# DLRM tower: two of four table look-ups as one rounded matmul per field and chunk, joined by VectorE, two items sooner

## The chip, the cores and the metric

One Trainium2 chip, all 8 of its cores. Each core computes 256 rows of the batch of 2048 and needs nothing from the others. The metric is the device time of the slowest core in microseconds: 144.75 us as the median of 3 runs (144.55 to 145.71). Cores 0 to 3 are one die, cores 4 to 7 the other.

## What is computed

For each batch row, 32 embeddings of 64 floats are fetched from 32 tables by id (14 tables have 1000 rows, 9 have 1250, the others 12500 or 125000). For each of the 496 pairs of fields r < c a bilinear form of the two embeddings with a 64x64 matrix of its own gives one number. The 496 numbers and 16 dense inputs pass through a network of 512, 256 and 1 outputs:

```
e = stack([tbl_f[ids[:, f]] for f in range(32)], axis=1)      # 2048 x 32 x 64
z = einsum('bni,oni,bno->bn', e[:, row], kernel, e[:, col])   # 496 pairs row < col
h = concatenate([z, dense_ctx], axis=1)                       # 512
h = maximum(h @ W_top1 + b_top1, 0)
h = maximum(h @ W_top2 + b_top2, 0)
y = h @ W_top3
```

All inputs and outputs are float32.

## The kernel before, in words

**Phases.** The 32 fields are taken in 16 phases of two. A phase brings its two embeddings, transposed, into `e_t[:, p]`: 64 partitions for each field, 256 batch columns. Twelve phases gather rows by indirect DMA (line 267, on POOL), TensorE transposes them (L332), and ScalarE copies the result from PSUM to `e_t` (L486) and half of it once more to `e_tail` (L488).

**Look-ups.** Phases 0, 2, 4 and 6 hold tables of 1000 rows, and gather nothing. Their two tables (`looked_in`, 128 partitions x 2 fields x 8 chunks x 64) are loaded whole, and VectorE forms one-hot columns from the ids (`one_hot_chunk`, L459: two instructions for a chunk, one for a field; 16 for a phase). TensorE multiplies them, chunk by chunk, 16 matmuls of 64 columns of table by 256 columns of one-hots (`look_up`, L342), which sum up in PSUM. In full float32 each such matmul is two records of the trace. The two fields' matmuls use different halves of the array's columns.

**Items.** The pairs are computed in items. Item i takes two units of a phase, four matmuls (`form`, L370, 8 records) into one of three PSUM slots `t_ps`, and VectorE multiplies the slot by `e_t` into `prod` (`multiply`, L453, 128x1024). Every fourth item, TensorE sums the products of four earlier ones with selector matmuls into `z_ps` (`sum_two`, L390). `form(i)` waits for the multiply of item i - 3, because of the three slots.

**Order.** Each engine runs its own queue, written out in program order. What matters here is the start. VectorE makes all one-hots of phases 0, 2 and 4, then alternates: multiply of item 0, two chunks of phase 6 (four instructions), multiply of item 1, two chunks, and so on up to the chunks before item 4. TensorE looks up phases 0 and 2, then forms items, and runs the transposes or the look-up of phase p ahead of item `transposed_before(p)`. The first item that needs phase 4 is item 3, the first that needs phase 6 is item 7; the list `FIRST_ITEM` holds these. Before the change phase 4 is looked up ahead of item 3, phase 6 ahead of item 6.

Loads of the pair matrices (`k_sb`, SP queue) from phase 8 on, and POOL's gathers of phases 5 and 7, wait until an earlier phase is in `e_t`. The one-hots of phases 4 and 6 lie in the columns of `k_sb` that phases 13 and 10 fill later.

## Time and profile before

| | us |
|---|---|
| median of 3 runs | 144.75 (144.55 to 145.71) |
| the profiled execution, device time | 145.14 |
| its slowest core (core 2), span of the profile | 143.5 |
| spans of the eight cores | 138.2 to 143.5 |
| TensorE busy, core 2 | 126.5 (88%) |
| VectorE busy, core 2 | 88.5 (62%) |

The span runs from a core's first to its last instruction; the device time is 1.64 us longer. The profile page is of core 2, and the trace holds all eight cores. A row of the timeline gives the start, the length and the work of one instruction, or of several of one kind in a row (x8); its last bracket is the time that the engine sat idle before it and what ended that. The granted clock is TensorE's, 1.00 for 2.4 GHz and 0.5 for 1.2 GHz.

### The profile page before, as it was taken

To read this page: it belongs to the slowest core of one execution; us is meant where nothing else is said; L and a number is where in the kernel's file an instruction comes from. 1 tells how busy PE (TensorE), PEld (TensorE's weight loads), DVE (VectorE), ACT (ScalarE), POOL (GpSimd) and SP (SyncE) were. 2 spreads that over 40 slices of the span, in tenths; PEclk is the share of its full clock that TensorE was granted. 3 is DMA by queue.
4 is the path that set the end of the run, shared out by engine and by line. 5 is a ranking of instruction groups with operands and counts; after the bars stand their busy time and mean duration, and the time that the engine had idled before them with its cause. 6 is when DMAs were issued, how large, how long until landed. Compare 5 with 4: busy or idle time off the path is not lost.

```text
span 143.5 us, 2816 instructions; the slowest of 8 cores (138.2 to 143.5 us)
## 1 busy us (share of the span) xinstructions
PE 126.5 (88%) x964; PEld 75.8 (53%) x964; DVE 88.5 (62%) x125; ACT 18.9 (13%) x46; POOL 57.5 (40%) x56
## 2 busy tenths in 40 slices
PE   0049677959789999999999999999999999999993
PEld 0036455637443645547466484664845647446880
DVE  0089998927343968596796967969677566542000
ACT  0300312021010210201020011200104022000133
POOL 2776297737550737253524535335001451600000
PEclk9999999999968999999999999999999999999999
DMA  1899986736333526272618940110000000000000
GB/s 29 184 271 235 278 267 195 162 95 202 87 91 114 186 52 240 21 245 35 257 18 255 342 160 18 18 23 9 9 0 7 0 0 5 0 0 0 0 0 5
DMA packets 6319, 14.76 MB, mean 103 GB/s; under 512 B 2073, under 2 KB 2586, under 8 KB 6178
## 3 DMA queue, kind: packets, MB, share of 16 engines
q1 hardware_dynamic: 4768, 13.00, 30.0%
q0 software_dynamic: 1536, 1.58, 5.9%
q8 instruction: 9, 0.15, 0.4%
q14 instruction: 4, 0.03, 0.1%
q10 hardware_dynamic: 2, 0.00, 0.0%
HBM read 14.57 MB, written 0.00 MB: 102 GB/s over the span
## 4 chain that ended last, share of the span: by engine, by line
PE 84%; DVE 6%; DMA 4%; issue 2%; ACT 1%; SPq 1%; ACTq 0%; DVEq 0%
PE t_ps L370 42%; PE z_ps L390 21%; PE e_ps L342 8%; DVE prod L459 6%; PE t_ps L395 5%; DMA wanted<-lookup_ids_in 4%; PE t_ps L362 3%; PE e_ps L332 2%; PE t_ps L414 2%; ACT e_t L486 1%; PE t_ps L420 1%; PE z_ps L332 1%; ACT h_sb L503 0%; SPq L293 0%; SPq L292 0%
## 5 line engine op out<-in xcount | busy, mean ns | idle before, releaser
L453 DVE TENSOR_TENSOR prod<-t_ps,e_t 128x1024 f32<-128x1024 f32 x57 | 67.6, 1220 | 31.3 <-PE t_ps L370 28.5
L267 POOL DMA_INDIRECT stage<-table,idx x48 | 49.7, 1035 | 49.1 <-PE t_ps L370 30.6
L370 PE MATMUL t_ps<-e_t,k_sb 64*128 64x256 f32 x480 | 61.7, 395 | 4.5 <-ACT e_t L486 3.7
L370 PEld LDWEIGHTS t_ps<-e_t,k_sb 64*128 64x128 f32 x480 | 45.2, 188 | 23.7 <-issue 20.7
L390 PE MATMUL z_ps<-prod,sel 128*32 128x512 f32 x248 | 30.7, 612 | 0.0
L342 PE MATMUL e_ps<-prod,looked_in 128*64 128x256 f32 x64 | 9.4, 459 | 10.3 <-DVE prod L459 10.3
L486 ACT COPY e_t<-e_ps 128x256 f32<-128x256 f32 x13 | 4.8, 372 | 77.1 <-PE e_ps L332 41.0
L390 PEld LDWEIGHTS z_ps<-prod,sel 128*32 128x32 f32 x248 | 6.5, 111 | 15.4 <-issue 15.4
L459 DVE TENSOR_SCALAR prod<-wanted,row_of 128x256 f32<-128x256 int32 x32 | 9.4, 371 | 7.6 <-DMA wanted<-lookup_ids_in 7.6
L275 POOL TENSOR_TENSOR prod<-t_sb,e_t 128x1024 f32<-128x1024 f32 x3 | 7.1, 2372 | 17.0 <-ACT t_sb L495 17.0
L342 PEld LDWEIGHTS e_ps<-prod,looked_in 128*64 128x64 f32 x64 | 6.1, 167 | 12.9 <-issue 11.9
L459 DVE TENSOR_SCALAR k_sb<-wanted,row_of 128x256 f32<-128x256 int32 x32 | 9.0, 346 | 0.0
L395 PE MATMUL t_ps<-z_sb,w_sb 128*128 128x256 f32 x32 | 7.4, 386 | 0.0
L342 PE MATMUL e_ps<-k_sb,looked_in 128*64 128x256 f32 x64 | 7.3, 382 | 0.0
L395 PEld LDWEIGHTS t_ps<-z_sb,w_sb 128*128 128x128 f32 x32 | 5.9, 190 | 2.4 <-issue 1.7
L342 PEld LDWEIGHTS e_ps<-k_sb,looked_in 128*64 128x64 f32 x64 | 4.4, 137 | 2.7 <-issue 0.7
L495 ACT COPY t_sb<-t_ps 128x1024 f32<-128x1024 f32 x3 | 3.0, 1012 | 16.9 <-PE t_ps L370 16.9
L488 ACT COPY e_tail<-e_ps 64x256 f32<-64x256 f32 x13 | 4.8, 366 | 0.1
L503 ACT ACTIVATE h_sb<-t_ps,b_sb 128x256 f32<-128x256 f32 x6 | 2.6, 471 | 16.3 <-PE t_ps L395 14.0
L332 PE MATMUL e_ps<-ident,stage 128*128 128x128 f32 x18 | 3.9, 300 | 0.0
L332 PEld LDWEIGHTS e_ps<-ident,stage 128*128 128x128 f32 x18 | 1.8, 140 | 4.0 <-issue 4.0
L362 PE MATMUL t_ps<-e_t,k_sb 64*64 64x256 f32 x32 | 3.9, 382 | 0.0
(20 smaller groups left out, 20.7 us busy)
## 6 DMA issues: line engine op xcount, KB each, us to landing
looked_in<-lookup_table SPq DMA_DIRECT2D x4, 512.0 KB, 6.4
wanted<-lookup_ids_in SPq DMA_DIRECT2D x4, 256.0 KB, 5.6
w_sb<-w_in SPq DMA_DIRECT2D x1, 1024.0 KB
k_sb<-k_in SPq DMA_DIRECT2D x1, 960.0 KB
k_sb<-k_in SPq DMA_DIRECT2D x1, 896.0 KB
k_sb<-k_in SPq DMA_DIRECT2D x1, 832.0 KB
stage<-table,idx POOLq DMA_INDIRECT x48
k_sb<-k_in SPq DMA_DIRECT2D x1, 768.0 KB
```

Source lines behind the costliest of these rows:

```text
L267: pool.indirect_dma_start(stage[:, p, sub, field, :], None, tables[2 * p + field], bass.IndirectOffsetOnAxis(ap=idx[:, column:column + 1]. ...
L275: nc.gpsimd.tensor_tensor(by_pairs(prod_slot(i)), by_pairs(t_sb[:]), rows_of(i), ALU.mult).then_inc(pool_multiplied, 1)
L332: last = nc.tensor.transpose(e_out(p)[:, sub * 128:(sub + 1) * 128], stage[:, p, sub].rearrange("p f d -> p (f d)"), ident[:])
L342: last = nc.tensor.matmul(e_out(p)[here], looked_in[:, n, field, j], one_hot[n][:, j, field], start=j == 0, stop=j == LOOKUP_CHUNKS - 1)
L362: last = nc.tensor.matmul(t_ps[here, slot, q, :], k_sb[rows, col:col + DIM], e_t[rows, m, :], start=q % 2 == 0, stop=q % 2 == 1)
L370: last = nc.tensor.matmul(t_ps[:, slot, 2 * a + b, :], k_sb[rows, col:col + 2 * DIM], e_t[rows, m, :], start=b == 0, stop=b == 1)
L390: last = nc.tensor.matmul(z_ps[32 * q:32 * q + 32], selector, two[:, q], start=place == 0, stop=place == 15 or i == ITEMS - 2)
L395: return nc.tensor.matmul(h1_out(n), w1_sb[:, b, n * 128:(n + 1) * 128], z_sb[:, b, :], start=starts and b == 0 and n % 2 == 0, stop=b == ...
L453: nc.vector.tensor_tensor(by_pairs(prod_slot(i)), by_pairs(t_ps[:, i % T_SLOTS]), rows_of(i), ALU.mult).then_inc(items_multiplied, 1)
L459: last = nc.vector.tensor_scalar(one_hot[n][:, j, field], wanted[:, n, field], row_of[:, j:j + 1], None, ALU.is_equal)
L486: nc.scalar.copy(e_t[:, p, :], e_out(p)).then_inc(e_t_ready, 1)
L488: nc.scalar.copy(e_tail[here, p // 2, :], e_out(p)[here]).then_inc(e_tail_ready, 1)
```

## The change

Phases 4 and 6 (`HALVED_PHASES`) are looked up in another way; phases 0 and 2 are not touched.

- ScalarE rounds the loaded table once to the reduced type float32r (`round_upper`, 128x1024), and VectorE subtracts that from the table for the rest, rounded too (`form_lower`, 128x1024). The two halves stand side by side as 128 weight columns (`halves`).
- TensorE runs one float32r matmul for each field and chunk (`look_up_halves`), 16 for a phase, 128 weight columns by 256. The upper half's sums come out in PSUM partitions 0 to 63, the lower's in 64 to 127, one field beside the other in a bank. The one-hots of these phases are float32r as well, in the same place.
- ScalarE copies the lower sums to SBUF (`copy_lower`, 64x512), and VectorE adds them to the upper ones, one instruction for a field, into `e_t` (`join`, 2 x 64x256). ScalarE then copies the tail from `e_t`. Semaphore `joined` takes the place of `e_t_ready` for the two phases (`wait_e_t`), for all that waits for them on TensorE, VectorE, SP and POOL.
- The look-ups are ahead of item 1 instead of 3, and ahead of item 5 instead of 6.

```diff
...
@@ -30,6 +31,9 @@
 LOOKUP_PHASES = list(LOOKUP_FIELDS)
 
 LOOKUP_CHUNKS = 8
+
+
+HALVED_PHASES = LOOKUP_PHASES[2:]
 
 ORDER = [f for f in range(FIELDS) if all(f not in pair for pair in LOOKUP_FIELDS.values())]
 for phase, pair in LOOKUP_FIELDS.items():
@@ -118,7 +122,7 @@
 
 def transposed_before(p):
 
-    return max(0, FIRST_ITEM[p] - (0 if p < 5 else 1 if p < 8 else 2))
+    return max(0, FIRST_ITEM[p] - (2 if p in HALVED_PHASES or p > 7 else 1 if p > 4 else 0))
 
 
 def transpose_before(item):
@@ -135,6 +139,15 @@
 def by_vector(i):
 
     return i + 1 - sum(j <= i for j in POOL_ITEMS)
+
+
+def wait_e_t(engine, p, copied_sem, joined_sem):
+
+
+    copied = [q for q in range(p + 1) if q not in HALVED_PHASES]
+    engine.wait_ge(copied_sem, len(copied))
+    if p in HALVED_PHASES:
+        engine.wait_ge(joined_sem, 2 * HALVED_PHASES.index(p) + 2)
 
 
 def wait_multiplied(engine, i, vector_sem, pool_sem):
...
@@ -170,11 +194,11 @@
         e_tail = sb("e_tail", [128, TAILS, N])
         prod = sb("prod", [128, PROD_SLOTS // 2, 4, 2, N])
 
-
         one_hot = [prod[:, 2 * n:2 * n + 2].rearrange("p a q j n -> p (a q j) n").rearrange(
-            "p (c f) n -> p c f n", f=2) for n in range(2)]
-        one_hot += [k_sb[:, unit_col(m, 0):unit_col(m, 0) + LOOKUP_CHUNKS * 2 * N].rearrange(
-            "p (c f n) -> p c f n", c=LOOKUP_CHUNKS, f=2) for m in (13, 10)]
+            "p (c f) n -> p c f n", f=2) for n in range(2)] + [one_hot_4, one_hot_6]
+
+        lower_out = sb("lower_out", [64, 2, N])
+        halves = [sb(f"halves_{p}", [128, 2, LOOKUP_CHUNKS, 2, DIM], F32R) for p in HALVED_PHASES]
         t_sb = sb("t_sb", [128, 4, N])
         w1_sb = sb("w1_sb", [128, Z_BLOCKS, H1])
         w2_sb = sb("w2_sb", [128, H1_BLOCKS, H2])
...
@@ -261,7 +290,7 @@
 
                         pool.wait_ge(items_formed, gather_after(p, field))
                     elif p >= 5:
-                        pool.wait_ge(e_t_ready, p - 3 + field)
+                        wait_e_t(pool, p - 4 + field, e_t_ready, joined)
                     for sub in range(SUBS):
                         column = (p * 2 + field) * SUBS + sub
                         pool.indirect_dma_start(
@@ -310,7 +339,7 @@
                 sp.dma_start(dense_sb[32 * q + 30:32 * q + 32], dense[q]).then_inc(dense_loaded, 16)
             for m in range(7, PHASES):
 
-                sp.wait_ge(e_t_ready, m - 3)
+                wait_e_t(sp, m - 4, e_t_ready, joined)
                 load_k(m)
                 if m == 7:
                     sp.dma_start(k_sb[:, K_COLS:], k_tails).then_inc(k_loaded[0], 16)
@@ -324,6 +353,9 @@
                 before = p - 2 if p in Z_BANK_PHASES else p - 1 if p - 1 not in Z_BANK_PHASES else p - 2
                 if before >= 0:
                     pe.wait_ge(e_tail_ready, before + 1)
+                if p in HALVED_PHASES:
+                    look_up_halves(p)
+                    return
                 if p in LOOKUP_PHASES:
                     look_up(p)
                     return
@@ -344,10 +376,26 @@
                                                 start=j == 0, stop=j == LOOKUP_CHUNKS - 1)
                 last.then_inc(transposed, 1)
 
+            def look_up_halves(p):
+
+
+                n = LOOKUP_PHASES.index(p)
+                at = HALVED_PHASES.index(p)
+                pe.wait_ge(upper_rounded, at + 1)
+                pe.wait_ge(lower_formed, at + 1)
+                pe.wait_ge(one_hot_ready, (n + 1) * LOOKUP_CHUNKS)
+                for field in range(2):
+                    for j in range(LOOKUP_CHUNKS):
+                        last = nc.tensor.matmul(
+                            e_ps[:, field], halves[at][:, field, j].rearrange("p h d -> p (h d)"),
+                            one_hot[n][:, j, field], start=field == 0 and j == 0,
+                            stop=field == 1 and j == LOOKUP_CHUNKS - 1)
+                last.then_inc(looked_up, 1)
+
             def form(i):
                 phase, units, group = ITEM_LIST[i]
                 slot = i % T_SLOTS
-                pe.wait_ge(e_t_ready, phase + 1)
+                wait_e_t(pe, phase, e_t_ready, joined)
                 if i >= T_SLOTS:
 
                     wait_multiplied(pe, i - T_SLOTS, items_multiplied, items_copied)
@@ -448,7 +496,7 @@
                 if ITEM_LIST[i][1] is None:
                     dve.wait_ge(e_tail_ready, ITEM_LIST[i][0] + 1)
                 else:
-                    dve.wait_ge(e_t_ready, ITEM_LIST[i][0] + 1)
+                    wait_e_t(dve, ITEM_LIST[i][0], e_t_ready, joined)
                 dve.wait_ge(items_formed, i + 1)
                 nc.vector.tensor_tensor(
                     by_pairs(prod_slot(i)), by_pairs(t_ps[:, i % T_SLOTS]), rows_of(i), ALU.mult
@@ -459,6 +507,20 @@
                     last = nc.vector.tensor_scalar(one_hot[n][:, j, field], wanted[:, n, field],
                                                    row_of[:, j:j + 1], None, ALU.is_equal)
                 last.then_inc(one_hot_ready, 1)
+
+            def form_lower(p):
+                at = HALVED_PHASES.index(p)
+                dve.wait_ge(upper_rounded, at + 1)
+                table = looked_in[:, LOOKUP_PHASES.index(p)]
+                nc.vector.tensor_tensor(halves[at][:, :, :, 1], table, halves[at][:, :, :, 0], ALU.subtract
+                                        ).then_inc(lower_formed, 1)
+
+            def join(p):
+
+                dve.wait_ge(lower_copied, HALVED_PHASES.index(p) + 1)
+                for field, here in enumerate(HALVES):
+                    nc.vector.tensor_tensor(e_t[here, p], e_ps[HALVES[0], field], lower_out[:, field], ALU.add
+                                            ).then_inc(joined, 1)
 
             dve.wait_ge(rows_loaded, 16)
             for n in range(2):
@@ -470,6 +532,11 @@
                     if j == 0:
                         dve.wait_ge(wanted_loaded[n], 16)
                     one_hot_chunk(n, j)
+                    if j == LOOKUP_CHUNKS - 1:
+                        form_lower(LOOKUP_PHASES[n])
+                for p in transpose_before(i):
+                    if p in HALVED_PHASES:
+                        join(p)
                 if i not in POOL_ITEMS:
                     multiply(i)
 
@@ -481,8 +548,27 @@
 
         @block.scalar
         def _(act):
+            def round_upper(p):
+                act.wait_ge(lookups_loaded[LOOKUP_PHASES.index(p)], 16)
+                at = HALVED_PHASES.index(p)
+                nc.scalar.copy(halves[at][:, :, :, 0], looked_in[:, LOOKUP_PHASES.index(p)]
+                               ).then_inc(upper_rounded, 1)
+
+            def copy_lower(p):
+                act.wait_ge(looked_up, HALVED_PHASES.index(p) + 1)
+                nc.scalar.copy(lower_out[:], e_ps[HALVES[1]]).then_inc(lower_copied, 1)
+
+            def copy_tail(p):
+                act.wait_ge(joined, 2 * HALVED_PHASES.index(p) + 2)
+                here = HALVES[p % 2]
+                nc.scalar.copy(e_tail[here, p // 2, :], e_t[here, p, :]).then_inc(e_tail_ready, 1)
+
             def copy_phase(p):
-                act.wait_ge(transposed, p + 1)
+                if p in HALVED_PHASES:
+                    copy_lower(p)
+                    copy_tail(p)
+                    return
+                act.wait_ge(transposed, p + 1 - sum(q < p for q in HALVED_PHASES))
                 nc.scalar.copy(e_t[:, p, :], e_out(p)).then_inc(e_t_ready, 1)
                 here = HALVES[p % 2]
                 nc.scalar.copy(e_tail[here, p // 2, :], e_out(p)[here]).then_inc(e_tail_ready, 1)
@@ -509,6 +595,9 @@
             for i in range(ITEMS):
                 for p in transpose_before(i):
                     copy_phase(p)
+
+                    if p + 2 in HALVED_PHASES:
+                        round_upper(p + 2)
                 if i in POOL_ITEMS:
                     copy_item(i)
                 if i == 36:
```

On TensorE, from the forming of item 0 (the first row) to the first sums. Before:

```order
L370 MATMUL t_ps<-e_t,k_sb 128x256 x4
L332 MATMUL z_ps<-ident,stage 128x128 x2
L370 MATMUL t_ps<-e_t,k_sb 128x256 x8
L342 MATMUL e_ps<-k_sb,looked_in 64x256 x16
L370 MATMUL t_ps<-e_t,k_sb 128x256 x4
L332 MATMUL z_ps<-ident,stage 128x128 x2
L370 MATMUL t_ps<-e_t,k_sb 128x256 x8
L342 MATMUL e_ps<-k_sb,looked_in 64x256 x16
L370 MATMUL t_ps<-e_t,k_sb 128x256 x8
L390 MATMUL z_ps<-prod,sel 32x512 x8
```

With the change (L389 is the new look-up, L418 the forming of items):

```order
L418 MATMUL t_ps<-e_t,k_sb 128x256 x4
L364 MATMUL z_ps<-ident,stage 128x128 x2
L389 MATMUL e_ps<-one_hot,halves 128x256 x16
L418 MATMUL t_ps<-e_t,k_sb 128x256 x12
L364 MATMUL z_ps<-ident,stage 128x128 x2
L418 MATMUL t_ps<-e_t,k_sb 128x256 x4
L389 MATMUL e_ps<-one_hot,halves 128x256 x16
L418 MATMUL t_ps<-e_t,k_sb 128x256 x12
L438 MATMUL z_ps<-prod,sel 32x512 x8
```

Phase 4's look-up has moved ahead of items 1 and 2, phase 6's ahead of item 5; three items now stand between it and the sums.

On VectorE, from the one-hots of phase 4 to the multiply of item 3. Before:

```order
L459 TENSOR_SCALAR k_sb<-wanted,row_of 128x256 x15
L453 TENSOR_TENSOR prod<-t_ps,e_t 128x4x256 [waits e_t_ready,items_formed]
L459 TENSOR_SCALAR k_sb<-wanted,row_of 128x256 [waits wanted_loaded6]
L459 TENSOR_SCALAR k_sb<-wanted,row_of 128x256 x3
L453 TENSOR_TENSOR prod<-t_ps,e_t 128x4x256 [waits e_t_ready,items_formed]
L459 TENSOR_SCALAR k_sb<-wanted,row_of 128x256 x4
L453 TENSOR_TENSOR prod<-t_ps,e_t 128x4x256 [waits e_t_ready,items_formed]
L459 TENSOR_SCALAR k_sb<-wanted,row_of 128x256 x4
```

With the change (L507 one-hots, L515 the lower half of a table, L522 the join, L501 multiplies; the second piece starts at the multiply of item 3):

```order
L507 TENSOR_SCALAR one_hot<-wanted,row_of 128x256 x15
L515 TENSOR_TENSOR halves<-looked_in,halves 128x16x64 [waits upper_rounded]
L501 TENSOR_TENSOR prod<-t_ps,e_t 128x4x256 [waits e_t_ready,items_formed]
L507 TENSOR_SCALAR one_hot<-wanted,row_of 128x256 [waits wanted_loaded6]
L507 TENSOR_SCALAR one_hot<-wanted,row_of 128x256 x3
L522 TENSOR_TENSOR e_t<-e_ps,lower_out 64x256 [waits lower_copied]
L522 TENSOR_TENSOR e_t<-e_ps,lower_out 64x256
...
L501 TENSOR_TENSOR prod<-t_ps,e_t 128x4x256 [waits e_t_ready,joined,items_formed]
L507 TENSOR_SCALAR one_hot<-wanted,row_of 128x256 x4
L515 TENSOR_TENSOR halves<-looked_in,halves 128x16x64 [waits upper_rounded]
L501 TENSOR_TENSOR prod<-t_ps,e_t 128x4x256 [waits e_t_ready,joined,items_formed]
```

The subtraction for phase 4 stands ahead of the multiply of item 0, its two joins ahead of that of item 1. The subtraction for phase 6 stands behind the last one-hots and ahead of the multiply of item 4.

## Rows read from the trace of the kernel before

**Rows 1.** The page: span; busy time, share of the span, instructions.

```profile
span 143.5 us, 2816 instructions; the slowest of 8 cores (138.2 to 143.5 us)
...
PE 126.5 (88%) x964; PEld 75.8 (53%) x964; DVE 88.5 (62%) x125; ACT 18.9 (13%) x46; POOL 57.5 (40%) x56
```

**Rows 2.** Cores: span and mean granted clock of each.

```profile
core 2: 143.5 us, clock 0.988
core 3: 142.2 us, clock 1.000
...
core 6: 138.2 us, clock 1.000
core 7: 141.1 us, clock 1.000
```

**Rows 3.** Core 6, timeline: start us, us, engine, line, work, idle before.

```profile
16.38 4.28 DVE L459 TENSOR_SCALAR k_sb<-wanted,row_of 128x256 f32<-128x256 int32 x16
...
19.63 0.36 ACT L488 COPY e_tail<-e_ps 64x256 f32<-64x256 f32 x1
...
20.09 1.13 PE L370 MATMUL t_ps<-e_t,k_sb 64*128 64x256 f32 x8 [0.82 <-ACT e_t L486]
...
21.33 1.22 DVE L453 TENSOR_TENSOR prod<-t_ps,e_t 128x1024 f32<-128x1024 f32 x1 [0.68 <-PE t_ps L370]
...
22.48 1.15 DVE L459 TENSOR_SCALAR k_sb<-wanted,row_of 128x256 f32<-128x256 int32 x4
...
23.66 1.23 DVE L453 TENSOR_TENSOR prod<-t_ps,e_t 128x1024 f32<-128x1024 f32 x1
...
24.34 3.67 PE L342 MATMUL e_ps<-k_sb,looked_in 128*64 128x256 f32 x32
...
32.24 3.67 PE L342 MATMUL e_ps<-k_sb,looked_in 128*64 128x256 f32 x32
...
35.84 2.14 PE L370 MATMUL t_ps<-e_t,k_sb 64*128 64x256 f32 x16
...
37.91 1.92 PE L390 MATMUL z_ps<-prod,sel 128*32 128x512 f32 x16
```

**Rows 4.** Groups of lines, core 2: busy us, mean ns, idle before.

```profile
L395 PE MATMUL t_ps<-z_sb,w_sb 128*128 128x256 f32 x32 | 7.4, 386 | 0.0
...
L495 ACT COPY t_sb<-t_ps 128x1024 f32<-128x1024 f32 x3 | 3.0, 1012 | 16.9 <-PE t_ps L370 16.9
...
L332 PE MATMUL z_ps<-ident,stage 128*128 128x128 f32 x6 | 1.3, 295 | 0.0
...
L479 DVE TENSOR_TENSOR z_sb<-z_ps,dense_sb 128x256 f32<-128x256 f32 x2 | 0.8, 419 | 3.6 <-PE z_ps L390 3.6
```

**Rows 5.** Core 3, timeline, where its die pauses.

```profile
33.13 3.96 PE L342 MATMUL e_ps<-k_sb,looked_in 128*64 128x256 f32 x32
...
37.48 0.46 PE L370 MATMUL t_ps<-e_t,k_sb 64*128 64x256 f32 x1 [0.38 <-issue]
...
38.93 2.29 PE L370 MATMUL t_ps<-e_t,k_sb 64*128 64x256 f32 x14 [0.25 <-issue]
...
41.15 1.92 PE L390 MATMUL z_ps<-prod,sel 128*32 128x512 f32 x16
```

**Rows 6.** Stretches of core 2: us, busy us of the engines, granted clock, DMA share, GB/s.

```profile
37.20:40.60 3.40, 2.21 (x14) 0.97 (x12) 1.02 (x2) 0.63 (x2) 0.83 (x1) 1.00 0.11 19
40.60:44.00 3.40, 3.40 (x16) 1.48 (x20) 2.02 (x2) 0.00 (x0) 1.88 (x2) 0.51 0.65 202
```

**Rows 7.** The chain that ended last, core 2: start us, us, what.

```profile
40.48 1.97 PE t_ps L370 x8
42.45 2.65 PE z_ps L390 x16
45.11 1.06 PE t_ps L370 x8
...
49.46 1.85 PE z_ps L390 x16
```

## What was predicted before the changed kernel ran

> **What bounds the kernel now.** I read the page first, then the cores, then the timeline of the start on three cores. TensorE is busy for 88% of the span, VectorE for 62% [rows 1]. Those are averages. From the first sums on, TensorE never waits for long, so a microsecond that TensorE gains or loses before them is gained or lost at the end. The change touches nothing behind them, so the question is when the first sums start. The cores differ. Core 2 is the slowest at 143.5 us, core 3 takes 142.2, core 7 takes 141.1, core 6 only 138.2, and only core 2 has a clock below 1.000 [rows 2].
>
> Core 6 shows the start undisturbed. Item 0 is formed at 20.09, phase 4 is looked up at 24.34 for 3.67 us, phase 6 at 32.24 for 3.67, items 6 and 7 follow at 35.84, and the sums start at 37.91 [rows 3]. TensorE is nearly always at work; VectorE makes one-hots for phase 4 until 16.38 + 4.28 = 20.66 and then alternates multiplies and one-hots. Core 3 is disturbed. Its phase 6 look-up ends at 33.13 + 3.96 = 37.09, then one record runs at 37.48 and forming goes on in earnest at 38.93, though no semaphore stands inside an item. From this look-up's start to the sums it takes 41.15 - 33.13 = 8.02 us [rows 5], where core 6 takes 37.91 - 32.24 = 5.67 [rows 3]. That pause of 2.35 us is on all four cores of die 0 at nearly the same time and on none of die 1; what causes it I can't read from the trace. On core 2 it costs more. TensorE is recorded busy for 2.21 of 3.40 us up to 40.60, and in the next stretch the granted clock is 0.51 [rows 6]. Eight records of forming take 1.97 us there and 16 of summing 2.65, where later ones take 1.06 and 1.85 [rows 7]. So core 2 loses 1.97 + 2.65 - 1.06 - 1.85 = 1.7 us to the clock.
>
> **What is removed.** Two look-ups of 3.67 us [rows 3]. In their place stand two of 16 matmuls with 128 weight columns and 256 moving ones. No row shows this matmul. A float32 matmul of this shape (L395) takes two records, 7.4 us for 32 of them, so 0.46 us each [rows 4]. If the rounded one does everything that this does, a look-up is 7.4 us; if it is one record of two, 16 x 0.23 = 3.7; the floor is a quarter, 0.115 each and 1.8 in all. The transposes are the nearest rows: one record each, whole 128x128 weights, and a mean of 295 ns for 128 columns, hardly shorter than the 386 ns of a two-pass record of 256 [rows 4], so much of a record is latency. I take 0.125, near the floor, because weights of this width don't hold the transposes up: 2.0 us a look-up. By the Trainium skill ("FP8 and Floating Point Precision", TensorE Precision Notes), true float32 takes four passes through the array, and reduced precision reads float32 and truncates it. One pass of four would make the look-up 1.8 us and the sum below 0.4 smaller; this trace shows two records a matmul and no pass count.
>
> **What is added to VectorE, in front of others.** Start-to-start, a multiply takes 22.48 - 21.33 = 1.15 us and four one-hots 23.66 - 22.48 = 1.18 [rows 3]. The subtraction has the multiply's 1024 columns, so 1.15, twice. A join is two instructions of 256 columns; the nearest row, L479, has two in 0.8 [rows 4], and I take 0.7 for half the partitions. In all 2 x (1.15 + 0.7) = 3.7 us, of which all but the last join stands ahead of phase 6's look-up or of multiplies that lead to it. Nothing is taken off VectorE. It also can't start phase 6's look-up by halves any more: the old one followed the one-hots chunk by chunk, the new one waits for all 16 and then for the subtraction.
>
> **ScalarE** gets 2 x 1.0 us of rounding (as L495, 1012 ns for 1024 columns [rows 4]) and a copy of 512 columns for each phase, 0.6 by interpolation between 0.36 for 256 [rows 3] and 1.01. The first rounding comes behind the tail copy that ends at 19.99 [rows 3], and ends at 21.0. The second has five microseconds of slack. SP's loads from phase 8 on and POOL's last gather of phase 7 wait for phase 4, which is ready 2 to 3 us sooner; they were not on the chain, so I cost them at nothing, hidden under the forming of items 3 to 9.
>
> **The walk, on core 6.**
> - 21.05 to 22.2: VectorE's subtraction for phase 4. TensorE has formed item 0 and transposed phase 3 by 21.6 and waits.
> - 22.3 to 24.3: new look-up 4. TensorE then forms items 1, 2 and 3, 1.03 each (two in 37.91 - 35.84 = 2.07 [rows 3]), transposes phase 5 (0.4, two overlapping records of 295 ns [rows 4]), forms item 4: done at 28.8.
> - VectorE: multiply 0 to 23.35, one-hots to 24.5, wait for the lower sums (24.3 + 0.6 and hops) until 25.0, join to 25.75. Then multiplies 1, 2 and 3 and the last 12 one-hots: 3 x (1.15 + 1.18) = 7.0, to 32.75. Subtraction for phase 6 to 33.9.
> - 33.95 to 35.95: new look-up 6. Items 5, 6 and 7 follow, 3.1 us, so the sums start at 39.05.
>
> That is 39.05 - 37.91 = **1.1 us later than before**, with TensorE idle from 28.8 to 33.95. What the halved look-ups save (2 x 1.7) and the spared waits of 0.8 lose against a VectorE chain that now sets the time of look-up 6. Two items sooner can't be had: the one-hots it needs are made between multiplies.
>
> **The clock.** An idle stretch of 5.1 us is longer than what preceded the fall on core 2, where TensorE was still busy for 2.21 of 3.40 us [rows 6]. So I expect the granted clock to fall to 1.2 GHz on most cores ahead of look-up 6 and to rise some microseconds into the work. Core 2 paid 1.7 us for one such stretch full of work; here a part of it is spent idle. I bound it by 0 and 2.6 and take 1.3. The Trainium skill ("TensorE: Matmul & The Clock Gate", What's actually happening) says that the throttled state is the default and activity releases it. By that rule the new idle stretch brings the throttled clock back; the fall on core 2 agrees.
>
> **Sum.** +1.1 + 1.3 = +2.4 us. Of the cores with the pause and no clock loss, core 3 is the slowest: 142.2 + 2.4 = 144.6. Core 2 gets 143.5 + 2.4 = 145.9, or 144.2 if its own 1.7 isn't paid again. With 144.6 and the 1.64 us outside the span (145.14 - 143.5) the device time is 146.2 in terms of the profiled execution, which is 0.4 above the median of the runs: 145.8. I add 0.2, since the slowest of eight cores is the one with the unluckiest clock: **146.0**. Own range 145.1 to 147.4.
>
> **Rivals.**
> - *The clock stays up*, or falls where little work is: +1.1 alone, 144.7. For it: core 3 paused too and kept a clock of 1.000 [rows 2, 5]. Against: its pause was 2.35 us, not 5. Chance 0.20.
> - *Faster: the pause is absorbed.* It falls into TensorE's new idle stretch, at 29 to 34, and costs nothing. It decides if the pause comes with the loads of `k_sb` that phase 4 releases, which come sooner now. Die 0 gains 2.35 and core 7 sets the end: 141.1 + 1.1 = 142.2, or 141.8 with look-ups of 1.8, and 143.0 in device time against the median if the clock holds; 144.4 if it doesn't. Against it: the idle stretch is VectorE's busy one, and VectorE paused too. Chance 0.20, half of it with the clock up.
> - *The rounded matmul is one record at 0.23.* Look-up 4 ends 1.7 later and its join pushes VectorE by as much, look-up 6 takes 1.7 more: +3.4, 149.4. At 0.46 each (the rounding saves nothing, so the change wouldn't do what it says), +10.8 and some 157. Chances 0.10 and 0.03.
> - *VectorE's new work is cheaper than I read* (subtraction and joins in half the time): -1.9, 144.1. Chance 0.05.
>
> Forecast 0.42. A run here can tell about 1%, 1.4 us, from no change: faster means under 143.3, slower over 146.2. Slower gets nearly half the forecast and the slow matmuls, with some weight for clocks that stay low: 0.40. Faster gets the absorbed pause with a good clock and a part of the cheap VectorE: 0.20. Same 0.40. The range runs from the absorbed pause, 143.1, to the clock's upper bound with slower matmuls, 148.2.
>
> **What would show it.** Look-up 6 starting over 13 us after item 0 is formed, right behind the second subtraction, with TensorE idle for about 5 us ahead of it and VectorE without a gap from 21 to 34. Sixteen records a look-up, 0.115 to 0.14 apart. A granted clock of 0.5 on most cores between 33 and 38. Die 0's pause still there, 2 us or more longer than die 1. The prediction is wrong if VectorE shows gaps in that stretch, if look-up 6 starts before 31, or if the two dies come out equal.

## The result and the profile after

The kernel is slower. Over six runs of each on one chip, the ratio of after to before is **1.0193, interval 1.0141 to 1.0245**: +2.8 us, between +2.0 and +3.6. Ratios, and the single times given here and below, leave out the executions in which one die was disturbed. The changed kernel took 147.7, 148.2 and 148.3 us; the median of all six is 149.25, against 145.36 before. The profiled execution took 150.22 us, because core 5 is long in it. Its other cores (142.4 to 145.4 us) are like those of the three runs (142.8 to 146.7 us), and I read them below.

The cores of the profiled execution (span and mean granted clock of each), beside [rows 2]:

```profile
...
core 0: 143.3 us, clock 0.976
core 1: 143.0 us, clock 0.988
core 2: 143.5 us, clock 0.976
...
core 5: 148.6 us, clock 0.966
core 6: 143.6 us, clock 0.988
core 7: 145.4 us, clock 0.965
...
```

No core has a clock of 1.000 any more; before, seven of eight had. Core 6 grew from 138.2 to 143.6 us. The pause has changed dies: cores 5 and 7 have it now, and cores 4 and 6 of the same die show none.

The page of core 5. TensorE's and VectorE's busy shares in 40 slices of 3.7 us, and the granted clock in tenths:

```profile
...
PE   0039877840199999999999999899999999999993
...
DVE  0089979761918668767967869388696485462000
...
PEclk9999999997559999999999999999999999999999
...
```

TensorE's share is 4, 0 and 1 in slices 9 to 11, and the clock is 7, 5 and 5 in slices 10 to 12.

The same stretch on core 6, which has no pause, as the timeline (start us, duration us, engine, line, what it does, count, idle time before it and its releaser). L418 forms, L389 is the new look-up, L501 a multiply, L507 one-hots, L515 the subtraction, L522 the join, L438 a sum:

```profile
...
21.42 1.13 PE L418 MATMUL t_ps<-e_t,k_sb 64*128 64x256 f32 x8 [0.82 <-ACT e_t L572]
...
23.86 2.13 PE L389 MATMUL e_ps<-one_hot,halves 128*128 128x256 f32 x16 [0.94 <-issue]
...
26.89 0.86 DVE L522 TENSOR_TENSOR e_t<-e_ps,lower_out 64x256 f32<-64x256 f32 x2 [0.84 <-issue]
...
27.78 1.23 DVE L501 TENSOR_TENSOR prod<-t_ps,e_t 128x1024 f32<-128x1024 f32 x1
...
28.92 1.18 DVE L507 TENSOR_SCALAR one_hot<-wanted,row_of 128x256 fp32r<-128x256 int32 x4
...
29.54 1.13 PE L418 MATMUL t_ps<-e_t,k_sb 64*128 64x256 f32 x8
...
33.40 1.27 DVE L507 TENSOR_SCALAR one_hot<-wanted,row_of 128x256 fp32r<-128x256 int32 x4
...
34.59 1.20 DVE L515 TENSOR_TENSOR halves<-looked_in,halves 128x1024 fp32r<-128x1024 f32 x1
...
36.04 3.40 PE L389 MATMUL e_ps<-one_hot,halves 128*128 128x256 f32 x16 [5.37 <-DVE halves L515]
...
39.38 2.00 PE L418 MATMUL t_ps<-e_t,k_sb 64*128 64x256 f32 x16
39.54 0.58 ACT L559 COPY lower_out<-e_ps 64x512 f32<-64x512 f32 x1 [9.07 <-PE e_ps L389]
40.22 0.87 DVE L522 TENSOR_TENSOR e_t<-e_ps,lower_out 64x256 f32<-64x256 f32 x2 [3.30 <-ACT lower_out L559]
41.12 3.49 DVE L501 TENSOR_TENSOR prod<-t_ps,e_t 128x1024 f32<-128x1024 f32 x3
...
42.62 1.93 PE L438 MATMUL z_ps<-prod,sel 128*32 128x512 f32 x16
...
```

VectorE has no gap from 27.78 to 36.9. TensorE is idle for 5.37 us, and what it waits for is the subtraction. Then its 16 matmuls take 3.40 us, where the first such look-up (at 23.86) took 2.13. Item 0 was formed at 21.42 here (20.09 before, because this start differs from run to run), so all events are counted from there: the look-up at +14.62 (before +12.15), the sums at +21.20 (before +17.82). The sums are **3.38 us later**, and nothing behind them gives it back.

The same stretch in windows (TensorE's busy us with its records, loads of weights, VectorE, ScalarE, POOL; then the granted clock):

```profile
...
32.10:35.47 3.37, 0.00 (x0) 0.00 (x0) 3.37 (x7) 0.00 (x0) 2.58 (x3) 1.00 0.70 200
35.47:38.88 3.41, 2.84 (x13) 2.87 (x14) 1.46 (x2) 0.00 (x0) 1.15 (x1) 0.50 0.05 10
38.88:42.30 3.42, 3.24 (x28) 2.59 (x27) 2.02 (x4) 0.99 (x2) 0.14 (x1) 1.00 0.04 12
...
```

A stretch without any record of TensorE, then one at half clock, which covers almost all of the look-up. All eight cores have such a stretch. It lasts 3.4 us here, 6.8 on core 2 and 10.2 on core 5. Before, one core had it.

Core 5, with the pause:

```profile
...
33.16 0.94 POOL L296 DMA_INDIRECT stage<-table,idx  x1 [0.27 <-issue]
36.63 1.23 DVE L501 TENSOR_TENSOR prod<-t_ps,e_t 128x1024 f32<-128x1024 f32 x1 [4.31 <-remote]
...
37.43 0.94 POOL L296 DMA_INDIRECT stage<-table,idx  x1 [3.33 <-remote]
...
40.39 3.75 PE L389 MATMUL e_ps<-one_hot,halves 128*128 128x256 f32 x16 [8.61 <-DVE halves L515]
...
```

VectorE stands still for 4.31 us and POOL for 3.33 at the same time, so TensorE's wait for VectorE becomes 8.61 us. The pause isn't absorbed: VectorE, which TensorE waits for, has it too.

### The profile page after: what moved, and what is told of

It reads as the page before. It is cut to its first block, busy times and chain, and to the rows that moved or that the text cites. A ratio compares the mean times of both kernels' runs of the same rounds, so it can differ in the third digit from the quotient of the medians.

```text
span 148.6 us, 2769 instructions; the slowest of 8 cores (142.4 to 148.6 us)
## 1 busy us (share of the span) xinstructions
PE 123.7 (83%) x932; PEld 76.5 (51%) x932; DVE 92.1 (62%) x131; ACT 21.4 (14%) x48; POOL 57.9 (39%) x56
## 4 chain that ended last, share of the span: by engine, by line
PE 74%; DVE 12%; DMA 4%; issue 3%; another core or an unknown queue 3%; ACT 2%; SPq 1%; DVEq 0%; ACTq 0%
PE t_ps L418 36%; PE z_ps L438 19%; DVE prod L507 6%; PE t_ps L443 5%; DMA wanted<-lookup_ids_in 4%; PE e_ps L389 4%; PE t_ps L410 3%; PE e_ps L374 2%; DVE one_hot L507 2%; PE t_ps L462 2%; PE e_ps L364 2%; DVE prod L501 2%; DVE halves L515 2%; PE t_ps L468 1%
## 5 line engine op out<-in xcount | busy, mean ns | idle before, releaser
L501 DVE TENSOR_TENSOR prod<-t_ps,e_t 128x1024 f32<-128x1024 f32 x57 | 67.1, 1219 | 27.3 <-PE t_ps L418 20.2
L418 PE MATMUL t_ps<-e_t,k_sb 64*128 64x256 f32 x480 | 60.9, 393 | 1.5 <-ACT e_t L572 0.8
L418 PEld LDWEIGHTS t_ps<-e_t,k_sb 64*128 64x128 f32 x480 | 44.8, 188 | 20.1 <-issue 16.7
L438 PE MATMUL z_ps<-prod,sel 128*32 128x512 f32 x248 | 29.9, 599 | 0.0
L507 DVE TENSOR_SCALAR prod<-wanted,row_of 128x256 f32<-128x256 int32 x32 | 9.2, 364 | 8.2 <-DMA wanted<-lookup_ids_in 8.2
L389 PE MATMUL e_ps<-one_hot,halves 128*128 128x256 f32 x32 | 5.9, 355 | 9.5 <-DVE halves L515 9.5
L438 PEld LDWEIGHTS z_ps<-prod,sel 128*32 128x32 f32 x248 | 6.4, 109 | 14.3 <-issue 14.3
L572 ACT COPY e_t<-e_ps 128x256 f32<-128x256 f32 x11 | 4.1, 374 | 61.2 <-PE e_ps L364 37.4
L389 PEld LDWEIGHTS e_ps<-one_hot,halves 128*128 128x128 f32 x32 | 5.4, 258 | 10.1 <-issue 10.1
L507 DVE TENSOR_SCALAR one_hot<-wanted,row_of 128x256 fp32r<-128x256 int32 x32 | 9.4, 361 | 0.0
L522 DVE TENSOR_TENSOR e_t<-e_ps,lower_out 64x256 f32<-64x256 f32 x4 | 1.7, 417 | 4.5 <-ACT lower_out L559 4.4
L574 ACT COPY e_tail<-e_ps 64x256 f32<-64x256 f32 x11 | 4.0, 366 | 0.1
```

Source lines behind the costliest of these rows:

```text
L389: last = nc.tensor.matmul(e_ps[:, field], halves[at][:, field, j].rearrange("p h d -> p (h d)"), one_hot[n][:, j, field], start=field == 0 ...
L418: last = nc.tensor.matmul(t_ps[:, slot, 2 * a + b, :], k_sb[rows, col:col + 2 * DIM], e_t[rows, m, :], start=b == 0, stop=b == 1)
L438: last = nc.tensor.matmul(z_ps[32 * q:32 * q + 32], selector, two[:, q], start=place == 0, stop=place == 15 or i == ITEMS - 2)
L501: nc.vector.tensor_tensor(by_pairs(prod_slot(i)), by_pairs(t_ps[:, i % T_SLOTS]), rows_of(i), ALU.mult).then_inc(items_multiplied, 1)
L507: last = nc.vector.tensor_scalar(one_hot[n][:, j, field], wanted[:, n, field], row_of[:, j:j + 1], None, ALU.is_equal)
L572: nc.scalar.copy(e_t[:, p, :], e_out(p)).then_inc(e_t_ready, 1)
```

## The experiments

Each group ran on a chip with the kernel before beside it. Two figures are given apart from times: the *sums' start* counted from item 0's forming on a core without the pause (+17.82 before, the change +21.20), and the median span of the less and of the more delayed die (138.75 to 139.25 and 142.6 to 142.85 us before, on three chips). The device time follows the second. The changed kernel itself ran again only on the chip of experiments 9 and 10 (experiment 11, dies 143.3 and 145.4), so experiments 1 to 8 are laid beside it from one chip to another.

**1. The idle stretch filled.** Forty spare rounded matmuls into a bank that look-up 6 overwrites.

```diff
+                if at == 1:
+                    for _ in range(40):
+                        nc.tensor.matmul(e_ps[:, 0], halves[0][:, 0, 0].rearrange("p h d -> p (h d)"),
+                                         one_hot[2][:, 0, 0], start=True, stop=True)
```

> The changed kernel with 40 spare rounded matmuls in TensorE's idle stretch ahead of phase 6's look-up; their result is overwritten. Theory (the fall of the clock costs time of its own): the granted clock stays at 1.00 from 14 us to the end, look-up 6 takes 2.1 us instead of 3.4 to 3.75, the three items behind it 3.1, and the time is 1.5 to 2.3 us under that of the changed kernel, some 146.2. Look-up 6 starts where it did, 14.6 us after item 0, since VectorE's chain isn't touched. Rival (the clock's fall is only a mark of waiting, the loss is all in VectorE's chain): 148.1, no change.

A single run gives the time, 145.1 us; the median of four is 147.4, dies 141.9 and 145.2 by their median spans. So the gain rests on the trace more than on the time. Core 1, whose clock stays at 1.000:

```profile
...
29.88 4.99 PE L386 MATMUL e_ps<-one_hot,halves 128*128 128x256 f32 x40
35.32 2.14 PE L393 MATMUL e_ps<-one_hot,halves 128*128 128x256 f32 x16 [0.45 <-DVE halves L519]
...
40.63 1.92 PE L442 MATMUL z_ps<-prod,sel 128*32 128x512 f32 x16
...
```

The look-up still waits for the subtraction and starts no sooner (+15.05; look-up 4 was 0.3 later on this core), but takes 2.14 us. The sums start at +20.36, on core 3 at +19.94, which is 0.85 and 1.25 us sooner than in the change. So TensorE's idleness lowered the clock, and that cost about 1.3 us of look-up. What is left, +2.1 to +2.5 at full clock, is VectorE's chain. On cores 0 and 2 the clock fell already ahead of look-up 4 (3.56 and 3.53 us), and their sums come at +21.6.

**2. The old places, the new look-up.**

```diff
-    return max(0, FIRST_ITEM[p] - (2 if p in HALVED_PHASES or p > 7 else 1 if p > 4 else 0))
+    return max(0, FIRST_ITEM[p] - (0 if p < 5 else 1 if p < 8 else 2))
```

> The changed kernel with the look-ups ahead of items 3 and 6, as before the change; all else stays. Theory (VectorE sets the time of look-up 6, wherever TensorE would run it): look-up 6 starts again about 14.7 us after item 0, right behind the second subtraction, but items 1, 2 and 5 have been formed by then; TensorE's longest idle stretch falls from 5.4 us to under 3, so the clock mostly holds. Sums start 19.4 us after item 0 instead of 21.2 to 22: 146.3 to 146.8. Rival (moving the look-ups sooner was a gain, and the rounding the loss): slower than the changed kernel, over 148.5.

It took 148.4 and 149.4 us, dies 142.65 and 146.0: my expectation was wrong, this isn't faster than the change. TensorE on core 1, and in the last row on core 0:

```profile
...
22.11 3.50 PE L418 MATMUL t_ps<-e_t,k_sb 64*128 64x256 f32 x16 [0.82 <-ACT e_t L572]
25.54 2.30 PE L389 MATMUL e_ps<-one_hot,halves 128*128 128x256 f32 x16
30.01 1.13 PE L418 MATMUL t_ps<-e_t,k_sb 64*128 64x256 f32 x8 [2.17 <-DVE e_t L522]
...
34.91 2.13 PE L389 MATMUL e_ps<-one_hot,halves 128*128 128x256 f32 x16 [1.44 <-DVE halves L515]
...
39.18 1.14 PE L418 MATMUL t_ps<-e_t,k_sb 64*128 64x256 f32 x8 [1.07 <-DVE e_t L522]
...
32.05 1.52 PE L418 MATMUL t_ps<-e_t,k_sb 64*128 64x256 f32 x8 [3.85 <-DVE e_t L522]
...
```

One long wait has become three. Item 3 now follows its look-up directly and waits 2.17 us for the join (3.85 on core 0), because the join is queued on VectorE behind multiplies and one-hots; item 7 waits 1.07 for the other. Look-up 6 begins at +15.1, the sums at +20.45, and on the other three clean cores at +20.9 to +22.2. The clock is up at look-up 6 (2.13), but it fell elsewhere, on every core: on core 1 ahead of items 1 and 2 (3.50 us for 16 records instead of 2.00), on the others behind the wait for the first join, and on three cores of the other die once more at the sums. So what this form saves at look-up 6 it loses at the joins, whose waits the change's places hide, and in clock elsewhere.

**3. The new places, the old look-up**, in the kernel before.

```diff
-    return max(0, FIRST_ITEM[p] - (0 if p < 5 else 1 if p < 8 else 2))
+    return max(0, FIRST_ITEM[p] - (2 if p in (4, 6) or p > 7 else 1 if p > 4 else 0))
```

> The kernel before with its full float32 look-ups of phases 4 and 6 ahead of items 1 and 5; nothing is rounded, subtracted or joined. Theory (the loss is VectorE's new work, not the places): VectorE makes the last one-hots by 13.2 us after item 0, look-up 6 follows chunk by chunk and ends 0.3 behind them, sums start 16.7 after item 0 instead of 17.8: about 1 us faster than before, 144.0, with no fall of the clock, since TensorE is fed every 1.2 us. Rival (the places are the fault): slower than before by 1 us or more, 146 and above.

TensorE on core 0:

```profile
...
20.11 1.14 PE L370 MATMUL t_ps<-e_t,k_sb 64*128 64x256 f32 x8 [0.82 <-ACT e_t L486]
...
36.67 1.92 PE L390 MATMUL z_ps<-prod,sel 128*32 128x512 f32 x16
...
```

The sums start at +16.56, as expected (core 2 the same; core 3 at +17.4, and core 1, whose clock fell, at +19.9). Dies 137.8 and 141.45, each 1.15 us below before. Yet the time is the same, where I expected 1 us less: 0.998, interval 0.994 to 1.003. In its profiled execution:

```profile
...
die 0 (median of its cores): 137.4 us, clock 1.000
die 1 (median of its cores): 141.2 us, clock 1.000
```

Core 7 alone has 143.0 us there. The time is that of the unluckiest core of the paused die, and 1 us on the medians disappears in it.

**4. No subtraction on VectorE.** ScalarE makes the second half by a second rounding, so the second half isn't the table's rest.

```diff
-                    if j == LOOKUP_CHUNKS - 1:
-                        form_lower(LOOKUP_PHASES[n])
...
+                nc.scalar.copy(halves[at][:, :, :, 1], looked_in[:, LOOKUP_PHASES.index(p)]
+                               ).then_inc(lower_formed, 1)
```

> The changed kernel with VectorE's two subtractions left out: ScalarE rounds the table twice, into both halves, so the lower half isn't the rest of the table. Theory (every microsecond on VectorE ahead of look-up 6 delays it by as much): look-up 6 starts 12.8 us after item 0 instead of 14.6, the idle stretch is 3.6 us instead of 5.4, and the time is 1.8 us lower, more if the clock then holds on some cores: 145.5 to 146.3. Rival (TensorE or ScalarE sets look-up 6, not VectorE): look-up 6 within 0.3 us of its old start, 148.

146.7 and 147.6 us, both over the 145.5 to 146.3 that I expected; dies 140.9 and 144.35. TensorE on core 0, where item 0 is formed at 19.74:

```profile
...
32.61 3.66 PE L389 MATMUL e_ps<-one_hot,halves 128*128 128x256 f32 x16 [3.98 <-DVE one_hot L507]
...
39.44 1.92 PE L438 MATMUL z_ps<-prod,sel 128*32 128x512 f32 x16
...
```

The look-up starts at +12.87, the sums at +19.45 to +19.7 on three of the four clean cores: 1.5 to 1.75 us sooner than in the change, for two subtractions, of which part of the first was already hidden. The releaser is now the last one-hot. Behind this idle stretch of 3.98 us the clock has fallen as well (3.66 us).

**5. By chunks.** The look-up takes each chunk as its one-hots come, and the second subtraction moves behind the fourth chunk, where TensorE can follow.

```diff
-                pe.wait_ge(one_hot_ready, (n + 1) * LOOKUP_CHUNKS)
-                for field in range(2):
-                    for j in range(LOOKUP_CHUNKS):
+                for j in range(LOOKUP_CHUNKS):
+                    pe.wait_ge(one_hot_ready, n * LOOKUP_CHUNKS + j + 1)
+                    for field in range(2):
...
+                    if n == 3 and j == 3:
+                        form_lower(6)
```

> The changed kernel with the new look-ups waiting for their one-hots chunk by chunk, as the old ones did, both fields of a chunk together, and with VectorE's second subtraction moved ahead, behind the fourth chunk of phase 6's one-hots. VectorE does exactly the same work. Theory (what costs is that look-up 6 starts only behind everything that VectorE does for it): the last one-hots come 14.5 us after item 0, look-up 6 ends 0.3 us behind them instead of 3.5 to 3.9 us behind the subtraction, and the sums start 18.0 us after item 0 on an undisturbed core instead of 21.2, near the 17.8 of the kernel before. Time about 145.3 if the clock holds, up to 146.5 if it falls. Rival (the added VectorE work costs its own 3.7 us however it is ordered): sums at 20 or later, 147.5 or more.

145.5 and 145.7 us, dies 140.8 and 143.35: most of the loss is gone. Core 7, item 0 at 18.91:

```profile
...
28.84 1.18 PE L389 MATMUL e_ps<-one_hot,halves 128*128 128x256 f32 x8 [0.19 <-DVE halves L515]
30.41 0.48 PE L389 MATMUL e_ps<-one_hot,halves 128*128 128x256 f32 x2 [0.39 <-DVE one_hot L507]
...
32.84 0.48 PE L389 MATMUL e_ps<-one_hot,halves 128*128 128x256 f32 x2 [1.23 <-DVE one_hot L507]
33.57 0.48 PE L389 MATMUL e_ps<-one_hot,halves 128*128 128x256 f32 x2 [0.25 <-DVE one_hot L507]
...
37.21 1.92 PE L438 MATMUL z_ps<-prod,sel 128*32 128x512 f32 x16
...
```

Pairs of matmuls of 0.48 us run between waits of 0.25 to 1.23, only the last pair lies behind the last one-hot, and the clock is 1.000. The sums start at +18.3, 2.9 us sooner than in the change and 0.5 later than before. About 1.3 of the 2.9 is the clock; against experiment 1's core 3, whose clock also stayed up (+19.94), the pieces are worth 1.6. Core 7 is the only one of the eight whose clock never falls. On core 6 it falls behind look-up 6, and the sums start at +19.2; on cores 4 and 5 it fell ahead of look-up 4 too (3.66 and 3.48 us), and they start at +20.9. VectorE does the same work as in the change. What cost the time was its place: in front of a look-up that waited for all of it. Two things are changed at once here, the wait by chunks and the place of the subtraction; which of them gives how much, this run doesn't separate.

**6. Only phase 6 halved**, chunk by chunk, phase 4 in float32, and the subtraction ahead of item 1's multiply.

```diff
-HALVED_PHASES = LOOKUP_PHASES[2:]
+HALVED_PHASES = LOOKUP_PHASES[3:]
...
+                    if n == 3 and j == 1:
+                        form_lower(6)
```

> Only phase 6 in rounded halves, phase 4 in full float32; both at the changed kernel's places, look-up 6 chunk by chunk; ScalarE rounds table 6 behind phase 3's copy, and the subtraction stands ahead of the multiply of item 1, where VectorE otherwise waits for TensorE 2.7 us. Theory (an addition to VectorE costs nothing in a gap, and a shorter look-up is worth only what sticks out behind the last one-hots): sums 16.3 us after item 0 on an undisturbed core, against 16.56 of the float32 kernel with the same places and 17.8 of the kernel before. Against the kernel before 0 to 1 us faster, 144.5 to 145.4. Rival (any halved look-up costs microseconds): sums at 18 or later, over 146.5.

1.010 of before, interval 1.005 to 1.015: slower, where I expected it even or up to 1 us faster. On two cores of the clean die the sums start at +16.89 and +17.09, 0.6 to 0.8 later than expected. On the other two the clock fell at the end of look-up 6 (24 records of forming take 4.55 us on core 6, where 24 earlier ones took 2.86), and they start at +18.3 and +18.5, where the rival had put them. The die medians are 138.7 and 143.1. On cores 1, 2 and 3, which have the pause, TensorE waits 2.3 to 2.4 us ahead of item 7 for the join.

**7. One load later.** Was the pause tied to the loads of `k_sb` that phase 4 releases? In the kernel before, SP waits one phase longer from phase 8 on.

```diff
-                sp.wait_ge(e_t_ready, m - 3)
+                sp.wait_ge(e_t_ready, m - 3 if m == 7 else m - 2)
```

> The kernel before with SP's loads of the pair matrices from phase 8 on released one phase later. It asks about the pause of 2 to 3 us that all engines of one die's cores show once in the first 45 us. If the pause comes from these loads, it moves back by the 2 to 8 us by which they move, or the slower die comes within 1 us of the other and the time falls by 2 us. If it doesn't come from them, the pauses stay between 26 and 40 us, one die stays 3 us longer, and the time is that of the kernel before, 145.4.

1.003, interval 0.998 to 1.007. The sums start at +17.82 on three clean cores (+19.45 on core 5), and on the paused die, here 0, at +20.1 to +22.5 (before, +19.9 to +21.5). The pause doesn't follow these loads.

**8. Half a look-up.** As 3, with every second chunk of look-ups 4 and 6 left out.

```diff
+                used = range(LOOKUP_CHUNKS) if p < 4 else range(1, LOOKUP_CHUNKS, 2)
```

> The float32 kernel with the look-ups ahead of items 1 and 5, with every second chunk of the look-ups of phases 4 and 6 left out on TensorE; all one-hots are still formed. It halves the look-up's time, 3.67 to about 1.9 us, at no cost on any other engine, which is the most that the rounding could give. Theory (VectorE's one-hots set when look-up 6 ends, so the length of a look-up is nearly worthless at these places): sums 16.2 us after item 0 on an undisturbed core against 16.56 with full look-ups, 0.4 us or less gained, 144.8 to 145.2. Rival (a shorter look-up is worth its 1.8 us each): sums at 13 to 15, 142 to 143.5.

The sums start at +14.97 to +15.09 on three clean cores (+16.7 on core 4, where the clock fell): 1.5 us sooner than in 3, where I expected 0.4. Look-up 4 at 1.95 instead of 3.67 lets multiply 1 start sooner, and with it the one-hots that look-up 6 waits for. So a shorter look-up 4 is worth most of its saving where VectorE gets nothing more to do. The time is still 145.0, median 145.1, with dies at 136.8 and 141.2.

**9 and 10. The one-hots of phase 6 in VectorE's gap**, six chunks behind item 1 and two behind item 2, with the halved phase 6 of experiment 6 (9; the subtraction behind the sixth chunk) and with float32 look-ups as in 3 (10).

```diff
-    return [(3, j) for j in range(LOOKUP_CHUNKS)][2 * item - 2:2 * item]
+    return [(3, j) for j in {1: range(6), 2: (6, 7)}.get(item, ())]
```

> As the kernel with phase 6 alone in rounded halves (places of the change, chunk by chunk), but six of its eight one-hot chunks and the subtraction stand ahead of the multiply of item 1, where VectorE waits 2.7 us for look-up 4, and the last two ahead of item 2. Theory (look-ups are worth their length once VectorE has everything ready before TensorE gets there): look-up 6 runs from 9.6 to 11.7 us after item 0, sums at 14.7 to 15.2 on an undisturbed core against 17.8 of the kernel before; 142.5 to 144 if the slower die gains the same, 144 to 145 if its pause eats a part. Rival (a halved phase costs whatever the order): 146 and more, as its version without the reordering had.

> The kernel before with the look-ups ahead of items 1 and 5 and the one-hots of phase 6 ahead of items 1 (six chunks) and 2 (two): the same reordering without any rounding. TensorE never waits for a one-hot then: look-up 6 from 9.6 to 13.2 us after item 0, sums at 16.3 on an undisturbed core. Against the kernel before 1.5 us less on such a core, 0.3 to 1.2 us less in the time, 144.2 to 145.1. The difference to the kernel with a halved phase 6 in the same order, 1.2 to 1.6 us, is what one rounded look-up is worth at best.

In 9 the sums start at +15.22 to +15.44 on the clean die, 2.4 to 2.6 us sooner than before, and its median span is 135.9. The paused die gets slower, 144.1 against 142.65, and the time is 147.0, against 145.1 of before (medians of all runs). TensorE on core 5 of it:

```profile
...
34.48 2.00 PE L418 MATMUL t_ps<-e_t,k_sb 64*128 64x256 f32 x16
41.28 1.90 PE L418 MATMUL t_ps<-e_t,k_sb 64*128 64x256 f32 x8 [4.80 <-DVE e_t L522]
43.11 2.79 PE L438 MATMUL z_ps<-prod,sel 128*32 128x512 f32 x16
...
```

Item 7 waits 4.80 us for the join, and eight records then take 1.90 instead of 1.13: the clock has fallen. It falls there on all four cores of that die, and the first 16 records of sums take 2.52 to 3.22 us instead of 1.92. The same order with float32 look-ups (10) has no join: three cores of the clean die start their sums at +15.66 (core 3 at +19.2), die medians 136.9 and 141.85, and the time is 1.002, interval 0.997 to 1.006. Its paused cores start their sums no sooner than those of 9 (+19.3 to +21.3 against +19.5 to +20.7), but on three of them the pause is spread over short waits of 0.2 to 0.7 us, and only core 5's clock falls. As I read it, what costs time in 9 is that the pause and the wait for the join form one stretch of 4.4 to 4.9 us, with a low clock behind it.

**11. The change once more**, on this third chip.

> The changed kernel once more, unaltered, on the chip of these runs, so that its cores can be laid beside those of the kernel before in the same runs. Median of the undisturbed die's cores 143 to 143.5 against 139 to 139.3 of the kernel before; sums 21.2 to 22.1 us after item 0 there; time 147.5 to 148.5.

146.9 and 148.9 us, median of six 149.0, dies 143.3 and 145.4: what was seen first. On core 0 the sums start at +21.05. On cores 1, 2 and 3 the clock had fallen ahead of look-up 4 too (3.65, 3.75 and 3.51 us instead of 2.13), and the sums start at +22.9, and at +24.7 on core 2. On the other die's four cores look-up 4 took 2.13.

No version is faster than the kernel before; the best of them are even with it.

## Why the prediction held, and where its terms were off

The forecast case came: look-up 6 behind the second subtraction, TensorE idle ahead of it, a lower clock. The size didn't: 147.7 to 148.3 us lie 1.7 to 2.3 above the 146.0, outside my own range for this case (145.1 to 147.4), and at the upper end of the whole range (148.2), one run just over it. That end stood for a clock at its upper bound and slower matmuls, and neither came; that the result still lies there is partly luck. Three terms follow that were off: the walk, the number of places where the clock falls, and the core from which the sum starts.

- **What bounds it** held: what is lost ahead of the sums is lost at the end. Core 6 loses 3.38 us at the sums and 5.4 in its span; of these 1.33 are its later start of item 0, ahead of all that the change touches, and 0.7 lie behind the start of the sums, which I can't place.
- **The new look-up**, priced 2.0, took 2.13 at full clock: 0.133 us a matmul, in one record. Behind the row stands the rule I had weighed, of the Trainium skill ("FP8 and Floating Point Precision", TensorE Precision Notes), that float32 takes four passes where reduced precision truncates. A quarter of 0.46 would be 0.115, so the measurement is a little above it. The rivals of 0.23 and 0.46 a matmul are out.
- **VectorE's work**: the subtractions took 1.23 and 1.20 (priced 1.15), a join 0.86 (0.7). The chain was as walked. From the first subtraction to the second it has one gap, 0.84 us ahead of the first join, which the walk has too, with 0.5.
- **The walk was short by 1.0 us.** It gave +1.1. On core 6, without the clock's part (3.40 - 2.13 = 1.27), it is 3.38 - 1.27 = **+2.1**, and experiment 1 with the clock up gives +2.1 to +2.5. The shortfall is in small items: look-up 4 starts at +2.44 instead of +2.2 (0.2) and is 0.13 longer; from its end to the join 0.9 instead of 0.7 (0.2); join and hop 0.9 instead of 0.75 (0.15); subtraction and hop to look-up 6 1.45 instead of 1.2 (0.25); the three pairs in between 6.8 instead of 7.0 (-0.2); look-up 6 another 0.13 and the rest 0.1. A little over half of the shortfall lies between engines, in three hand-overs that I had put too low (0.15 behind the first subtraction, 0.2 behind look-up 4, 0.2 behind the second subtraction); the rest is durations, the join's 0.15 and the look-ups' 0.13 each above all.
- **The clock**, priced 1.3 with bounds 0 and 2.6, took 1.27 on core 6. On cores 2, 3 and 4, low for longer, the sums start at +21.6 to +22.05, up to 0.9 later. Where it falls ahead of look-up 4 as well, the sums lie at +22.9 (experiment 11), 1.9 later than on core 0, and at +24.7 on the core where item 0 came first. I named only one place where it can fall. That TensorE is throttled in the idle state and work releases it is the rule of the Trainium skill ("TensorE: Matmul & The Clock Gate", What's actually happening) that I had put beside the fall; by that rule the trace agrees: idle 5.37 us, then 0.50, and with the stretch filled 1.00.
- **The two terms together**: 2.4 by the sum, 3.4 measured on the cleanest cores, of which the time shows 2.8. The two dies' medians rose by 4.55 and 2.75 (experiment 11): the more delayed die sets the time, and lost less.
- **The start of the sum** was too low. I put the 2.4 on core 3's 142.2 us, not on core 2's 143.5, since core 2's loss to the clock need not be paid again. That left only 1.25 of the 2.4 against the median of 144.75, where 2.8 was measured. In each of the three runs the slowest core lay on the more delayed die, at 146.1 to 146.7 us and with a mean clock of 0.953 to 0.977. From 143.5 the same terms give some 147.3. No run separates this term from the others.
- **The pause is not absorbed**, as the argument against that rival said: VectorE pauses too. Of the rival's condition, the loads: with them one phase later the pause stayed where it was (7).
- **The signs I had named**: look-up 6 over 13 us behind item 0 (14.6), TensorE idle for about 5 (5.37; 3.40 on core 0, 4.22 on core 2), VectorE without a gap but for the 0.84 that the walk had, 0.115 to 0.14 a matmul (0.133), half clock on most cores (on all, in part until after 38). One missed: the pause was to stay on die 0 with 2 us or more between the dies. It was on die 1, and the dies' medians lie 0.95, 1.4 and 2.25 us apart in the three runs. The rivals in which the clock stays up, or VectorE's new work is half as long, are out.
- **SP and POOL at nothing** held in effect. On core 0 TensorE waited 1.76 us for a gather (+9.45), which I hadn't foreseen, but that is inside the time in which it would wait for the subtraction anyway: that core's sums start at +21.21.

Shown by an experiment, on cores without the pause: that the subtractions cost 1.5 to 1.75 us (4), that VectorE's work ahead of an all-or-nothing wait costs 1.6 us more than in pieces (5 against 1), that the idle stretch lowers the clock and costs about 1.3 (1), that the new places with the old look-up cost nothing (3). Open is what lowers the clock on some cores ahead of look-up 4 and not on others, and what the pause is. In every profiled run cores of one die, not always the same, have it: they lose 2 to 4.5 us, some 25 to 41 us in, in waits of several engines for which no semaphore is the reason.

## What to carry to other kernels

Before an operation on the bounding engine is halved, add up what the halving puts on the engine that feeds it, and in which place: here 2 x (3.67 - 2.13) = 3.1 us less of look-ups cost 1.23 + 1.20 + 0.86 + 0.87 = 4.2 us of VectorE. Where a new form of an operation waits for all its inputs and the old one followed them piece by piece, keep the pieces; the same work in pieces gave back 2.9 us on the best core, 1.3 of it by the clock. And a gain counts only on the core that sets the time: look at the slower die before an edit is believed.

## What the runs showed of the hardware

- The granted clock fell as early as at 22 to 25 us (0.74 and 0.62 in 3.5 us on cores 1 and 3 in experiment 11), when TensorE had been busy for 2.68 and 2.25 of the 3.5 us before. I had expected it only behind an idle stretch of microseconds.
- 16 rounded matmuls of 128 weight columns and 256 moving ones take 2.13 us at the full clock and 3.75 at half; sixteen float32 records of forming take 2.00 and 3.50 (experiment 2, core 1).
- In a time set by the slowest of eight cores, gains of 0.8 to 1.65 us on the slower die's median (experiments 10, 3 and 8) don't show, nor do 1.15 to 2.45 on the other's.
